# Eleven constant tensors of a convolution and mixture-of-experts kernel, packed into one array with one load

**Profiler page.** One profiled execution on the slowest core, in us unless ns is written; L12 is line 12 of the kernel. 1 busy time (PEld: TensorE's weight loads), 2 busy tenths in 40 slices (PEclk: granted clock), 3 DMA queues, 4 the chain that ended last, 5 costly groups with the idle time before them and its releaser, 6 DMA issues.

```text
span 475.0 us, 9086 instructions; the slowest of 8 cores (470.3 to 475.0 us)
## 1 busy us (share of the span) xinstructions
PE 380.2 (80%) x2096; PEld 298.6 (63%) x2096; DVE 339.3 (71%) x505; ACT 246.7 (52%) x422; POOL 241.9 (51%) x260
## 2 busy tenths in 40 slices
PE   0000000998999899899999999999999999999994
PEld 0000000797867588688877886987787678688682
DVE  1667767847779569966878688377776887666665
ACT  0001000176698577546886565378756555666562
POOL 6002420053010488898367686523876684477673
PEclk9999999999999899999999999999999999999999
DMA  7999999650003629624906090084064207715600
GB/s 202 291 321 298 331 333 324 226 136 2 2 1 74 155 53 222 155 85 95 205 1 154 9 213 18 1 195 105 18 137 101 53 20 144 154 47 109 151 21 17
DMA packets 12849, 61.50 MB, mean 129 GB/s; under 512 B 2816, under 2 KB 5504, under 8 KB 10624
## 3 DMA queue, kind: packets, MB, share of 16 engines
q1 hardware_dynamic: 10992, 59.01, 47.3%
q10 hardware_dynamic: 1808, 1.93, 1.7%
HBM read 54.91 MB, written 3.61 MB: 123 GB/s over the span
## 4 chain that ended last, share of the span: by engine, by line
PE 71%; DMA 17%; DVE 6%; issue 3%; ACT 1%; SPq 0%; DVEq 0%; POOLq 0%; POOL 0%; ACTq 0%
PE slot L1426 42%; DMA amring<-in_x 14%; PE slot L1476 10%; PE ye L1476 9%; PE slot L1270 7%; DVE amall L937 3%; DMA amring<-gates_d 2%; PE ye L1343 1%; DVE h L1158 1%; PE ye L1353 1%; PE ye L1363 1%; DMA gates_d<-gT 0%; DVE amall L968 0%; ACT s L859 0%; ACT tokb L769 0%
## 5 line engine op out<-in xcount | busy, mean ns | idle before, releaser
L859 ACT ACTIVATE s<-slot,b_sb 128x392 f32<-128x392 f32 (+1 forms) x252 | 148.1, 631 | 69.5 <-PE slot L1426 56.6
L1158 DVE SCALAR_TENSOR_TENSOR h<-slot,b_sb,s 128x392 f32<-128x392 f32 (+1 forms) x203 | 130.6, 680 | 52.5 <-ACT s L859 47.4
L1426 PE MATMUL slot<-toka,mw 128*128 128x392 f32 x576 | 155.3, 351 | 3.5 <-DVE h L1158 1.8
L1426 PE MATMUL slot<-tokb,mw 128*128 128x392 f32 x576 | 150.7, 343 | 0.0
L1426 PEld LDWEIGHTS slot<-toka,mw 128*128 128x128 f32 x576 | 101.8, 188 | 26.8 <-issue 26.0
L1426 PEld LDWEIGHTS slot<-tokb,mw 128*128 128x128 f32 x576 | 104.5, 188 | 2.9 <-issue 2.5
L670 POOL TENSOR_TENSOR pprod<-yes,amring 128x392 f32<-128x392 f32 x51 | 58.1, 1139 | 71.7 <-ACT yes L872 51.3
L684 POOL TENSOR_TENSOR acc<-acc,pprod 128x392 f32<-128x392 f32 x62 | 66.8, 1078 | 13.0 <-POOL pprod L670 12.7
L684 POOL TENSOR_TENSOR acc<-acc,prod 128x392 f32<-128x392 f32 x62 | 65.1, 1050 | 9.9 <-DVE prod L1187 1.3
L937 DVE TENSOR_REDUCE amall<-amring 128x1 f32<-128x1568 f32 x28 | 50.0, 1786 | 19.7 <-DMA amring<-in_x 19.5
L1476 PE MATMUL slot<-h,w_sb 128*64 128x392 f32 x232 | 47.0, 515 | 2.1 <-DVE h L1158 2.1
(11 more groups left out here) (126 smaller groups left out, 369.3 us busy)
## 6 DMA issues: line engine op xcount, KB each, us to landing
amring<-gates_d SPq DMA_DIRECT2D x32, 784.0 KB, 9.3
amring<-in_x SPq DMA_DIRECT2D x29, 784.0 KB, 8.2
out<-acc SPq DMA_DIRECT2D x16, 196.0 KB, 9.9
xin<-in_x SPq DMA_DIRECT2D x3, 784.0 KB, 7.8
q_oth<-q_own SPq DMA_DIRECT2D x6, 391.5 KB, 8.4
amring<-in_x SPq DMA_DIRECT2D x3, 392.0 KB, 7.0
mstage<-in_w ACTq DMA_DIRECT2D x1, 1152.0 KB, 6.9
amring<-in_x SPq DMA_DIRECT2D x2, 196.0 KB, 7.0
```

The lines of the kernel that those rows point to most:

```text
L859: act.activation(s_sb[k % 2][:, a], g_slot(k)[:, a, 0:TN], ACT.Silu, bias=b13_sb[:, expert_of(k), 0:1]).then_inc(s_done, 1 if halves(k) el ...
L1158: dve.scalar_tensor_tensor(h_ring(p, k)[:, a], u_slot(k)[:, a, 0:TN], b13_sb[:, expert_of(k), 1:2], s_sb[k % 2][:, a], ALU.add, ALU.mult). ...
L1426: ins = pe.matmul(out[:, a, 0:TN], mw[:, expert_of(k), w, part, :], tok[par][a][:, tokens(k)], start=(part == HIGH), stop=(part == LOW))
```

**Starting point.**

| what | value |
|---|---|
| time, median of 2 runs | 475.29 us (474.69 to 475.89) |
| time of the profiled execution | 476.55 us |
| its span, slowest core (core 4) | 475.0 us |
| spans of the 8 cores | 470.3 to 475.0 us |
| TensorE busy | 380.2 us, 80% |
| VectorE busy | 339.3 us, 71% |
| ScalarE busy | 246.7 us, 52% |
| GpSimd busy | 241.9 us, 51% |
| DMA | 12849 packets, 61.50 MB; 2816 packets under 512 bytes |
| chain that ended last | PE 71%, DMA 17% (amring<-in_x 14%), DVE 6% |

**Reference program.**

```python
# x: (32, 64, 56, 56)
ws = jnp.maximum(jnp.mean(jnp.abs(w)), eps)
qw = jnp.clip(jnp.round(w / ws), -1.0, 1.0)                     # times ws: the weights used
amax = jnp.maximum(jnp.max(jnp.abs(x), axis=(0, 2, 3), keepdims=True), eps)
xs = 127.0 / amax                                               # one scale per channel, over all images
qx = jnp.clip(jnp.round(x * xs), -128.0, 127.0)
x = conv3x3(qx / xs, qw * ws) + bias                            # 64 -> 64 channels, padding 1
xn = group_norm(x, gn_scale, gn_bias)                           # 32 groups
t = tokens(xn)                                                  # one per position, 64 channels
probs = softmax(t @ Wg)                                         # 8 experts; the top 2, renormalised, are the gates
h = silu(t @ w1[e] + b1[e]) * (t @ w3[e] + b3[e])               # inner width 128
ye = h @ w2[e] + b2[e]
out = x + sum_e(gates[e] * ye) + shared_expert(t)               # the shared one has no gate
```

**Patch.** The eleven constants are laid side by side, row by row, in one DRAM array of 128 rows of 912 floats (3648 bytes); the two with 98 rows are padded with zeros. One SBUF tensor of that shape takes them with one load, and the old names become slices of it. The full count of `w_in` is 16 instead of 176.

```diff
+PACK = [9 * C, E, 1, 1, 1, 2 * NE, NE, P, RB, GRP * E, E]
+PACKED = sum(PACK)
...
-        wstage = sb("wstage", [P, 3, 3, C])
+        packed = sb("packed", [P, PACKED])
+        places = iter(range(len(PACK)))
+
+        def part(rows=P):
+
+            i = next(places)
+            return packed[0:rows, sum(PACK[:i]):sum(PACK[:i + 1])]
+
+        wstage = part().rearrange("p (a b c) -> p a b c", a=3, b=3)
+        gstage = part()
+        cb_sb = part()
+        gns_sb = part()
+        gnb_sb = part()
+        b13_sb = part().rearrange("p (e w) -> p e w", w=2)
+        b2_sb = part()
+        group_sb = part()
+        ident_sb = part(RB)
+        fold_sb = part()
+        rev_sb = part(RB)
...
-        W_DMAS = 16 * 11
+        W_DMAS = 16
...
-            def w_load(dst, src):
-                act.dma_start(dst, src).then_inc(w_in, 16)
-
-            w_load(wstage[:], wT)
-            w_load(gstage[:], wg)
-            w_load(cb_sb[:], cb)
-            w_load(gns_sb[:], gns)
-            w_load(gnb_sb[:], gnb)
-            w_load(b2_sb[:], b2)
-            w_load(b13_sb[:], b13)
-            w_load(group_sb[:], group)
-            w_load(ident_sb[:], ident)
-            w_load(fold_sb[:], fold)
-            w_load(rev_sb[:], rev)
+            act.dma_start(packed[:], consts_in).then_inc(w_in, 16)
...
+    def padded(v):
+
+        v = np.asarray(v).reshape(len(v), -1)
+        return np.concatenate([v, np.zeros((P - len(v), v.shape[1]), v.dtype)])
+
+    consts_in = np.concatenate([padded(v) for v in (
+        conv_w, twice(L1_conv_Wg), twice(L0_conv_bias)[:, None], twice(L1_conv_gn_scale)[:, None],
+        twice(L1_conv_gn_bias)[:, None], b13.transpose(2, 1, 0), twice(b2.T), group, np.eye(RB, dtype=np.float32), fold,
+        rev)], axis=1)
```

More of the change, by code:

```diff
@@ L234, in tok_parts, with conv_moe @@
     return 2 * xn_parts(n, tiles) - 1 + a
-def conv_moe(nc, x, wT, w13, w2, wg, cb, gns, gnb, b13, b2, group, ident, fold, rev, out):
+def conv_moe(nc, x, consts_in, w13, w2, out):
     ctx = ExitStack()
@@ L253, in conv_moe @@
         w2_sb = sb("w2_sb", [P, NE, C])
-        gstage = sb("gstage", [P, E])
         wg_r = sb("wg_r", [P, GRP, GRP, 2, E], F32R)
[L258 to L266, removed]
         half_sb = sb("half_sb", [P, P])
@@ L1546 @@
     conv_w = np.concatenate([conv_rows[:, :, order] for order in TAP_ORDER])
-    shared = {
-        "wT": conv_w,
-        "w13": twice(w13.transpose(2, 1, 0, 3)),
-        "w2": w2.transpose(1, 0, 2),
-        "wg": twice(L1_conv_Wg),
-        "cb": twice(L0_conv_bias)[:, None],
-        "gns": twice(L1_conv_gn_scale)[:, None],
-        "gnb": twice(L1_conv_gn_bias)[:, None],
-        "b13": b13.transpose(2, 1, 0),
-        "b2": twice(b2.T),
-        "group": group,
-        "ident": np.eye(RB, dtype=np.float32),
-        "fold": fold,
-        "rev": rev,
-    }
+    def padded(v):
[5 more added lines that the diff above has]
+        rev)], axis=1)
+    shared = {"consts": consts_in, "w13": twice(w13.transpose(2, 1, 0, 3)), "w2": w2.transpose(1, 0, 2)}
     shared = {k: np.ascontiguousarray(v) for k, v in shared.items()}
```

**Effect.** The kernel needs nearly the same time, 0.44% less.

The changed kernel took 473.36 us in the median, against 475.31 us for the kernel before on the same chips. The ratio is 0.9956, with a 95% interval of 0.9947 to 0.9965: 0.44% faster, about 2.1 us.

The account below looks back on a forecast made before the run. Loads of x bind the kernel until the scale is known, at 91 us. Constants' DMA time of 3.8 us falls to 1.4, so 2.4 us go; 2.3 us were taken off 475.3, giving 473.0 us, range 470.8 to 475.3.

Parts of the forecast that it names:

- Where it bounds, and what is off the path: Up to the scale, 91 us, x's loads bind; constants' landing, ScalarE's table load and GpSimd's copies are off the path.
- The total: Whole kernel: 2.3 us off 475.3, so 473.0 us; within 2% has a chance of 0.96.
- The term in it: DMA time of the constants before the scale: 3.8 us, packed 1.4 us, so 2.4 us go.
- The forecast's reserve: Loads of x before the scale: a smaller gain if memory, not packets, holds x back; no size given.
- The comparison of rounds: Chain's waits for x: 9.63, 9.30, 8.29 us, later 7.44; three at 7.44 save 4.9 us, constants' bytes keep 1.4.
- The rival, slower by the biases at odd offsets: 252 SiLU activations in the loop: 30 ns each adds about 7.6 us, about 481 us; no chance of its own given.

**Why the prediction was right in its total, and one term was mis-sized.**

**The main cause.** The change takes many short rows out of the stretch in which the loads of x bound the kernel. With the eleven loads put back into the packed tensor, and nothing else undone, the ratio to the kernel before was 0.9994 (0.9981 to 1.0007), where the change has 0.9956 (0.9947 to 0.9965). With only seven narrow constants (rows of 4 to 72 bytes, 23 KB) put back as seven loads it was 1.0010. With the packed array cut into eight loads of whole rows it stayed at 0.9954. So the short rows cost it, the narrow ones in loads of their own above all, and the number of loads by itself does not.

**Where it bounds, and what is off the path: right.** The forecast said that x's loads bound the kernel up to the scale, that the constants' early landing is worth nothing, and that all behind the scale only starts earlier. The constants landed at 9.7 instead of 35.3 us, yet the maximum over all images started 1.83 us earlier (86.94 instead of 88.77 us, mean of the cores), and from there to the end it took 383.0 us as against 383.2. The time fell by 2.1 us.

**The total: right, in part by luck.** Forecast were 2.3 us less and 473.0 us; the ratio gives 0.9956 x 475.3 = 473.2 us. The term from which the 2.3 us came was off by more than a factor of three, and a term that the forecast left out made up for it.

**The term in it: mis-sized.** The forecast said that the small rows kept the DMA engines busy for 3.8 us, that the packed array needs 1.4 us, and that the difference of 2.4 us goes. In the window that holds the constants alone (2 to 82 us, mean of the cores), their queue was busy 3.29% of 80 us, 2.6 us, before, and 2.49%, 2.0 us, after. So busy time gave only 0.6 us. The 3.8 us came out of a window of core 4, from 0 to 90 us, in which the expert weights were loaded too, and these were priced at the rate of x's rows, which was too low a price; core 4 alone had 3.2 us before and 2.4 us after, more than the mean. The packed array likewise took more than 1.4 us. The forecast also said that most of the constants' bytes are in rows of 4 to 512 bytes. By the shapes it is the other way: 295 of 454 KB are the 128 rows of 2304 bytes of the convolution weights, whose packets took 175 ns each, 1.4 of the 2.6 us. The 1220 short rows with all completions had the other 1.2 us.

The greater part of the gain is a term that the forecast did not have: engines at rest beside the short rows. They rested 3.49% of 80 us before and 1.31% after, a difference of 1.7 us. Rest and busy time together give x 2.4 us more, but x's own rate in its packets' time was 1% lower after (24.45 MB in 93.2% against 24.98 MB in 96.2% of 80 us, 328 and 325 bytes per ns), 0.8 us. Left are about 1.6 us, which is the same as the 0.53 MB more of x in the window. Beside it stand the 1.83 us by which the maximum started earlier. Two errors of about the same size hid each other: too much busy time, and no time at rest.

The forecast's reserve, a smaller gain if the memory and not the packets holds x back, may be seen in these 0.8 us. From 12 to 36 us, where the engines rested 6.4% of the time before and 0.4% after, x came in at 336 bytes per ns of its packets' time before and at 326 after. What slows the packets when the engines rest less is not shown.

The other chip shows the same. With eleven loads and with eight loads of long rows, the constants' queue was busy 2.95% and 2.84%, but the engines rested 2.70% and 0.97%, and the maximum started at 86.32 and 85.22 us, 1.1 us apart in the mean of the cores of one profiled execution each. The times, of the slowest core in the median of all runs, were 472.80 and 470.84 us.

**The comparison of rounds: only half of an argument.** The forecast set the waits for x of 9.63, 9.30 and 8.29 us against a later one of 7.44 us. On the slowest core of the changed kernel these three were 8.05, 8.13 and 7.93 us, but later rounds were 7.48 and 7.91 us: 7.44 was a low one. The wait ahead of the three, which the forecast did not look at, was 12.84 instead of 10.55 us. That the long rounds went away is right; a level taken from a single round was too low.

**The rival, slower by the biases at odd offsets: not seen.** The 252 SiLU activations took 633 ns after and 631 before, and 631 with the packed tensor and eleven loads. Of the 30 ns at which the rival was priced nothing is there.

**What stays open.** Neither the count of rows nor their bytes gives the whole price. 1408 more rows of 304 bytes in one load cost 0.20%, about 1.0 us; 1280 rows of 8 bytes in one load cost 0.31%, about 1.5 us; but 866 rows of 4 to 72 bytes in seven loads cost 0.54%, about 2.6 us, and at the low end of its interval still 0.38%, 1.8 us. Each price is a difference to the 0.9956 of the changed kernel, which has 0.09% to either side of its own; the first two are not clear of each other, the third is clear of the first. Narrow rows in loads of their own leave the engines at rest most: 2.4% to 2.7%, against 1.6% to 1.9% for the short rows in one load. Many loads with long rows do not (1.0%). What holds the engines in between was not isolated; the records tell how long a packet took, and not what its engine did before the next.

**What to carry to other kernels.**

Where a stream of loads bounds a stage, look at what else the DMA engines do in it, by packets and not by bytes: here 23 KB in 866 narrow rows and seven loads cost about as much (2.6 us) as 467 KB in one load of 128 long rows (1.9 us). Read two numbers in a window that holds only the load in question, the busy share of its queue and what all queues leave of 100; the second was the greater here. An earlier landing by 26 us was worth nothing by itself, as its readers were in order behind something else. And a total that comes true does not confirm its terms: measure each of them.

**What the runs showed of the hardware.**

- A short packet takes little time itself, but costs more than that. By the packets' records up to 60 us (mean of all cores) a 4-byte row of a constant took 9 ns, one of 72 bytes 13 ns, of 304 bytes 26 ns, of 512 bytes 32 ns, of 2304 bytes 175 ns (143 ns on another chip) and of 3648 bytes 202 to 250 ns; a row of x, 6272 bytes, took 306 ns. At some 10 ns the 866 narrow rows are 9 us on one engine and 0.5 us on sixteen, but put back alone they cost 2.6 us, and at the low end of the interval 1.8 us. Over the whole change, the rest of 1.7 us on sixteen engines is 28 us for 1376 packets fewer, about 20 ns for each, twice what the packet itself takes. The Trainium skill, "DMA: Bandwidth & Descriptors", section "Specifications", puts the smallest transfer for full rate at 512 bytes and says that below it the engine reads, modifies and writes; the direction agrees with these runs, in which 1408 rows of 304 bytes cost 1.0 us; that 1280 rows of 8 bytes cost more, 1.5 us, is not clear of noise.
- How long the constants took to land went far more by their packets than by their bytes, 454 to 477 KB in all four kernels of one chip: 256 packets were in at 14.4 us, 1552 (in one load) at 26.8 us, 1440 (in two) at 30.6 us and 1520 (in eleven, the last issued at about 8 us) at 34.9 us. It did not go by the count of packets alone, as the 1552 were in before the 1440. Between their first and their last packet, while the 1520 packets of the kernel before ran, 1443 rows of x were loaded, about one to one (mean of the cores); beside the 1440 packets it was 1263 rows, beside the 1552 packets of the single load 1019. An estimate from this: 1520 packets over 16 engines are 95 each, and with one row of x of 306 ns between two of them they take 29 us, where they took 32 us, from 2.8 to 34.8 us. The Trainium skill, the same page, section "Queues, rings and completion order", says that each engine goes round-robin between the queues that have work and drains a whole packet, there a group of typically 9 to 17 descriptors, before it switches. By that rule a queue of tiny rows gets its turn as seldom as one of large ones; the count of one to one agrees with it, the 1019 beside 1552 less well.
